# First sums among the last products in a one-core graph layer, statistics of two groups together, left parts spread late

## The chip, the cores and the metric

One NeuronCore of a Trainium2 chip runs the kernel. The metric is the device time of one execution in microseconds (us).

## The reference, cut to what matters

```python
h = jnp.maximum(layernorm(x), 0.0)                 # x: 2048 x 256, below "h" takes x's place
type_sum = adj @ h                                 # adj: 2048 x 2048 of zeros and ones
attn_a = sigmoid(concat([type_sum, h]) @ Wa.T + ba)
attn_b = sigmoid(concat([type_sum, h]) @ Wb.T + bb)
hh = h @ W_sa
s_left, s_right = hh @ a_sa[0, :256], hh @ a_sa[0, 256:]
scores = s_left[:, None] + s_right[None, :]
e = where(adj != 0, exp(-leaky_relu(scores, 0.01)), 0.0)
x_a = (e / (sum(e, axis=1) + 1e-5)) @ hh
x_b = adj @ (h @ W_gcnb) + b_gcnb
out = x + sigmoid(attn_a * x_a + attn_b * x_b)
```

## The kernel before, in words

The five engines have queues written out by hand; each runs its list in order and waits on semaphores. Precision is kept by splitting each float32 operand into a high part and a low part (the difference).

**The first part** makes two tables of 16 blocks of 128 nodes. x is loaded in five pieces. `measure` and `variance` (VectorE) give the statistics of a group of four blocks, `standard_deviation` (ScalarE) the root, `inverse_deviation` (VectorE) the factors. `normalise` writes the normalised blocks; for groups 2 and 3 POOL does all four. `turn_tokens` (TensorE, PE in the rows) transposes a group into PSUM banks 4 and 5, and `hidden_hi` (ScalarE) and `hidden_lo` (VectorE) write hnT. `h_products` and `g_products` make one unit each: six products into one of PSUM banks 0 to 3, taken by `h_high` or `g_high` (ScalarE), then `h_low` or `g_low` (VectorE). A unit's bank is free once the unit four places earlier has been taken by both. `g_high` also takes four columns `own`, with the left and right part of each node's score. `spread_left` (PE) transposes the left parts of a group across the partitions into bank 6, and `take_left` (ScalarE) copies them to `left_all`. PE's order puts group g's spread behind the first product of group g+1, and all 32 units and four spreads ahead of the first sum.

**The second part** goes through 8 row blocks of 256 rows and, in each, 8 tiles of 256 nodes: 64 tiles n. For a tile the work is, in this order: `argument` (VectorE, score from the turned adjacency and the left part), `leak` and `exponential` (ScalarE), `high_part` (VectorE, e_hi), `low_part` (POOL, e_lo), and `take_adj` (ScalarE, adjT). Then PE runs `sum_adj`, 8 products on the g table, and `sum_att`, 12 products on the h table. Tile t of any row block needs only node blocks 2t and 2t+1 of the tables. Row blocks 2k and 2k+1 need the left parts of group k. The even row blocks accumulate in banks 4 to 7, the odd ones in 0 to 3. Rings of six tiles hold score, adjT, e_hi and e_lo. The constants say how many tiles ahead of PE's tile n each engine's loop works: 5 for arguments, 4 for leaks, 3 for exponentials, 2 for the rest. Early in each row block the loops also finish the one before (`take_sums`, the gates, `blend`, `squash`, `finish`).

**Adjacency.** `load_piece` (POOL's queue) loads half a row block, four tiles, and casts it to bf16. `turn_piece` (SP's queue) transposes it in two DMAs.

The lists that the change touches are behind `standard_deviation(0)` on ScalarE (line 428 on), `measure(0, 1, 2, 3)` on VectorE and `keep_warm(WARM)` on PE (line 842 on), and POOL's from `normalise(0, 2)` on.

Of the kernel before, what the change touches and what calls it, by code (L numbers as in the profile page):

```python
# [4 lines left out]
P = 128  # L5


def graph_layer(nc, x, adj, w_sa, a_sa, w_gcnb, b_gcnb, wa, ba, wb, bb, out):
    f32, f32r, bf16 = mybir.dt.float32, mybir.dt.float32r, mybir.dt.bfloat16
    ALU, ACT = mybir.AluOpType, mybir.ActivationFunctionType  # L10
# [5 lines left out]
    DC = D // P  # L16
    JB = N // P
    GROUP = 4
    GROUPS = JB // GROUP
    GW = GROUP * P  # L20
# [22 lines left out]

    ARGUE, LEAK, RAISE, SPLIT = 5, 4, 3, 2
    SCORE_RING = 6
# [8 lines left out]
    ROW_A, ROW_WA, ROW_WB, GATE_ROWS = 0, 4, 8, 12  # L54
    X_LOADS = [GROUP // 2, GROUP // 2] + [GROUP] * (GROUPS - 1)
    UNIT_BANKS = 4
    UNITS = 2 * JB
# [3 lines left out]
    with ExitStack() as ctx:  # L61
# [61 lines left out]
        hnT_out = bank[4:6]  # L123
        spread_out = bank[6]
        w_saT_out = bank[6]
# [72 lines left out]
        def x_load(b):  # L198
            return next(i for i in range(len(X_LOADS)) if b < sum(X_LOADS[:i + 1]))

        def unit(j, g):

            return UNITS_A_GROUP * (j // GROUP) + GROUP * g + j % GROUP

# [65 lines left out]
        def _(pool):  # L270
# [14 lines left out]
            def normalise(g, *members):  # L285
                pool.wait_ge(rstd_ready, g + 1)
                if g >= 2:
                    pool.wait_ge(xn_turned, DC * (g - 1))
                for i in members:
                    b = g * GROUP + i  # L290
                    last = nc.gpsimd.tensor_scalar(xn[:, g % 2, i, :], x_sb[:, b, :], rstd[:, b:b + 1],  # L291
                                                   neg_mean_rstd[:, b:b + 1], ALU.mult, ALU.add)
                last.then_inc(xn_pool_ready, 1)
# [32 lines left out]
            split_w_cat(0, slice(0, D))  # L326
            split_w_cat(1, slice(D, CAT))
            normalise(1, 2, 3)
            pool.wait_ge(x_loaded[-1], 16)
            load_piece(0)  # L330
            normalise(2, *range(GROUP))
            load_piece(1)
            load_piece(2)
            normalise(3, *range(GROUP))
            for n in range(SPLIT):
# [15 lines left out]
        def _(act):  # L351
# [5 lines left out]

            def standard_deviation(g):
                act.wait_ge(var_ready, g + 1)
                tokens = slice(g * GROUP, (g + 1) * GROUP)  # L360
                nc.scalar.activation(std[:, tokens], mean_var[:, tokens, 1], ACT.Sqrt, bias=LN_EPS).then_inc(std_ready, 1)
# [29 lines left out]
            def take_left(g):  # L391
                act.wait_ge(left_spread, g + 1)
                nc.scalar.activation(left_all[:, g * GW:(g + 1) * GW], spread_out[:, :], ACT.Copy,  # L393
                                     scale=1.0 / LIFT).then_inc(left_ready, 1)
# [55 lines left out]
            g_high(2, 3)  # L450
            standard_deviation(2)
            h_high(4)
            take_left(0)
            h_high(5, 6, 7)
            g_high(4, 5)
            hidden_hi(2)
            g_high(6, 7)
            standard_deviation(3)
            h_high(8)
            nc.scalar.activation(warm[:, :], ident[:, 0:1], ACT.Exp)  # L460
            take_left(1)
            h_high(9, 10, 11)
            leak(0)
            g_high(8, 9)
            hidden_hi(3)
            g_high(10, 11)
            exponential(0)
            h_high(12)
            take_left(2)
            h_high(13)  # L470
            leak(1)
            h_high(14)
            exponential(1)
            h_high(15)
            g_high(12)
            leak(2)
            g_high(13)
            exponential(2)
            g_high(14, 15)
            take_adj(0)  # L480
            leak(3)
            take_adj(1)
            take_left(3)
            for n in range(ALL):
                s, t = divmod(n, TILES)
                if n + LEAK < ALL:
                    leak(n + LEAK)
                if s >= 1 and t == WEIGH:
                    gate_exponential(s - 1)
                if n + RAISE < ALL:  # L490
                    exponential(n + RAISE)
                if n + SPLIT < ALL:
                    take_adj(n + SPLIT)
                if s >= 1 and t == SQUASH:
                    squash(s - 1)
# [6 lines left out]
        def _(dve):  # L502
# [4 lines left out]

            def variance(g):
                dve.wait_ge(stats_ready, (g + 1) * GROUP)
                for b in range(g * GROUP, (g + 1) * GROUP):  # L510
                    last = nc.vector.bn_aggr(mean_var[:, b, :], stats[:, b, :])
                last.then_inc(var_ready, 1)

            def inverse_deviation(g):
                blocks = slice(g * GROUP, (g + 1) * GROUP)
                dve.wait_ge(std_ready, g + 1)
                nc.vector.reciprocal(rstd[:, blocks], std[:, blocks]).then_inc(inverse_ready, 1)
                dve.wait_ge(inverse_ready, g + 1)
                nc.vector.scalar_tensor_tensor(neg_mean_rstd[:, blocks], mean_var[:, blocks, 0], -1.0, rstd[:, blocks],  # L519
                                               ALU.mult, ALU.mult).then_inc(rstd_ready, 1)  # L520
# [123 lines left out]
            h_low(2, 3)  # L644
            measure(8, 9)
            g_low(0, 1)
            hidden_lo(1)
            g_low(2, 3)
            measure(10, 11)
            variance(2)  # L650
            h_low(4)
            inverse_deviation(2)
            h_low(5, 6, 7)
            measure(12)
            g_low(4, 5)
            hidden_lo(2)
            g_low(6, 7)
            measure(13, 14, 15)
            variance(3)
            h_low(8)  # L660
            inverse_deviation(3)
            argument(0)
            h_low(9, 10, 11)
            g_low(8, 9)
            hidden_lo(3)
            g_low(10, 11)
            argument(1)
            h_low(12, 13)
            high_part(0)
            h_low(14)  # L670
            argument(2)
            h_low(15)
            g_low(12)
            argument(3)
            high_part(1)
            g_low(13, 14, 15)
            argument(4)
            dve.wait_ge(bias_loaded, 48)
            for n in range(ALL):
                s, t = divmod(n, TILES)  # L680
# [31 lines left out]
        def _(pe):  # L712
# [64 lines left out]
            def g_products(*blocks):  # L777
                pe.wait_ge(w_cat_lo_ready, 2)
                for j in blocks:
                    product(unit(j, 1), CAT, tokens_of(j), (w_cat_hi, w_cat_lo))  # L780

            def spread_left(g):
                pe.wait_ge(own_ready, GROUP * (g + 1))
                if g >= 1:
                    pe.wait_ge(left_ready, g)
                for b in range(GROUP):
                    j = g * GROUP + b
                    last = nc.tensor.transpose(spread_out[:, b * P:(b + 1) * P],
                                               own[:, j, LEFT:LEFT + 1].broadcast_to([P, P]), ident[:, :])
                last.then_inc(left_spread, 1)  # L790

            def wait_accumulators(s, acc_kind, r):
                if s == 0:
                    pe.wait_ge(left_ready, GROUPS)
                    pe.wait_ge(hnT_lo_ready, DC * GROUPS)
                elif s == 1:
                    pe.wait_ge(unit_hi_taken, UNITS)
                    pe.wait_ge(unit_lo_taken, UNITS)
# [5 lines left out]
            def sum_adj(n, r):  # L804
                s, t = divmod(n, TILES)
                pe.wait_ge(adjT_ready, n + 1)
                if n == 0:
                    pe.wait_ge(unit_lo_taken, UNITS)
                    pe.wait_ge(unit_hi_taken, UNITS)
                    pe.wait_ge(consts_ready, 1)  # L810
# [10 lines left out]
            def sum_att(n, r):  # L821
# [17 lines left out]
                return last  # L839

            pe.wait_ge(ident_ready, 1)
            keep_warm(WARM)
# [14 lines left out]
            g_products(6, 7)  # L857
            h_products(8)
            spread_left(1)
            h_products(9, 10, 11)  # L860
            g_products(8, 9)
            turn_tokens(3)
            g_products(10, 11)
            h_products(12)
            spread_left(2)
            h_products(13, 14, 15)
            g_products(12, 13, 14, 15)
            spread_left(3)
            for n in range(ALL - CLOSING):
                for r in BOTH:  # L870
                    sum_adj(n, r)
                for r in BOTH:
                    last = sum_att(n, r)
                last.then_inc(tile_summed, 1)
            for r in BOTH:
# [28 lines left out]
```

## Time and profile before

| | us |
|---|---|
| median of 3 runs | 205.04 (205.01 to 207.07) |
| profiled execution | 208.56 |
| its span | 206.5 |
| PE busy | 194.6 (94%) |
| VectorE (DVE) busy | 178.7 (87%) |
| ScalarE (ACT) busy | 154.6 (75%) |
| POOL busy | 138.7 (67%) |
| mean granted PE clock | 0.981 |

Times in rows are microseconds from the start of the span. PE rows show a product's whole passage, so starts, not durations, give its pace. A row with x4 merges four instructions. The bracket at a row's end is the idle time of that engine just before, and what ended it. The busy time of a VectorE instruction includes time in which it waits for a port.

### The profile page before, as it was taken

What the parts mean: (1) busy time and instruction counts of PE and PEld (TensorE: products, weight loads), DVE (VectorE), ACT (ScalarE), POOL (GpSimd) and SP (SyncE); (2) the same over time, 40 slices, a digit from 0 to 9 for tenths busy, and PEclk for the clock granted to TensorE, in tenths of its full rate; (3) what the DMA queues carried; (4) which work ended last, traced back from release to release, by engine and by line L of the source; (5) the groups of instructions that cost most, each with busy time, mean ns of one, the idle gap of its engine ahead of it and who ended that gap; (6) DMA issues with size and microseconds to landing.
All of it is one profiled execution on the core that took longest, in us unless ns stands there. A gap on an engine that the chain in (4) does not pass through costs nothing.

```text
span 206.5 us, 4438 instructions
## 1 busy us (share of the span) xinstructions
PE 194.6 (94%) x1563; PEld 191.7 (93%) x1563; DVE 178.7 (87%) x324; ACT 154.6 (75%) x349; POOL 138.7 (67%) x118
## 2 busy tenths in 40 slices
PE   7998997949999999999999999999999999999991
PEld 7888986939999999999999999999999999999991
DVE  1689686885882999999999999999999999999773
ACT  2645759899998778797789669976988697879210
POOL 1441613248974759985998599679858994998650
PEclk9999999985999999999999999999999999999998
DMA  5907699205578527584766467556865676210011
GB/s 172 333 7 115 120 143 200 63 0 80 127 101 154 104 52 101 114 146 105 102 152 105 102 102 166 93 112 106 164 122 92 123 153 104 52 51 3 2 51 51
DMA packets 43485, 21.91 MB, mean 106 GB/s; under 512 B 34620, under 2 KB 39368, under 8 KB 43464
## 3 DMA queue, kind: packets, MB, share of 16 engines
q0 software_dynamic: 4352, 8.39, 28.3%
q1 hardware_dynamic: 38656, 13.11, 25.9%
q8 instruction: 12, 0.20, 0.4%
q10 hardware_dynamic: 456, 0.14, 0.3%
q14 instruction: 9, 0.07, 0.2%
HBM read 19.54 MB, written 2.10 MB: 105 GB/s over the span
## 4 chain that ended last, share of the span: by engine, by line
PE 83%; DVE 5%; ACT 5%; issue 4%; POOL 2%; POOLq 0%; DVEq 0%
PE bank L816 15%; PE bank L817 15%; PE bank L830 15%; PE bank L832 15%; PE bank L831 15%; PE bank L762 3%; PE bank L715 3%; POOL xn L291 1%; PE bank L751 1%; ACT score L401 1%; DVE stats L506 1%; ACT h_hi L382 1%; DVE hnT_lo L533 1%; ACT L460 1%; ACT left_all L393 1%
## 5 line engine op out<-in xcount | busy, mean ns | idle before, releaser
L310 POOL TENSOR_TENSOR e_lo<-score,e_hi 128x512 fp32r<-128x512 f32 x64 | 101.8, 1592 | 40.0 <-DVE e_hi L566 39.4
L566 DVE CAST e_hi<-score 128x512 fp32r<-128x512 f32 x64 | 70.6, 1105 | 4.0 <-ACT score L407 3.1
L830 PE MATMUL bank<-h_hi,e_hi 128*128 128x258 f32 x256 | 73.1, 286 | 0.0
L832 PE MATMUL bank<-h_hi,e_lo 128*128 128x258 f32 x256 | 72.8, 284 | 0.0
L831 PE MATMUL bank<-h_lo,e_hi 128*128 128x256 f32 x256 | 72.5, 283 | 0.0
L401 ACT ACTIVATE score<-score,own 128x256 f32<-128x256 f32 x128 | 58.4, 507 | 16.8 <-DVE score L559 15.3
L816 PE MATMUL bank<-g_hi,adjT 128*128 128x258 f32 x256 | 65.4, 287 | 2.1 <-ACT left_all L393 2.1
L817 PE MATMUL bank<-g_lo,adjT 128*128 128x258 f32 x256 | 65.3, 286 | 0.0
L559 DVE SCALAR_TENSOR_TENSOR score<-adj_turned,left_all 128x512 f32<-128x512 bf16 x64 | 53.1, 832 | 0.0
L816 PEld LDWEIGHTS bank<-g_hi,adjT 128*128 128x128 f32 x256 | 49.5, 193 | 2.3 <-ACT adjT L414 2.3
L817 PEld LDWEIGHTS bank<-g_lo,adjT 128*128 128x128 f32 x256 | 49.4, 193 | 0.0
L831 PEld LDWEIGHTS bank<-h_lo,e_hi 128*128 128x128 f32 x256 | 49.1, 192 | 0.0
L832 PEld LDWEIGHTS bank<-h_hi,e_lo 128*128 128x128 f32 x256 | 49.0, 191 | 0.0
L830 PEld LDWEIGHTS bank<-h_hi,e_hi 128*128 128x128 f32 x256 | 48.8, 191 | 0.0
L414 ACT ACTIVATE adjT<-adj_turned 128x512 fp32r<-128x512 bf16 x64 | 39.7, 621 | 0.2 <-PE bank L832 0.2
L407 ACT ACTIVATE score<-score 128x512 f32<-128x512 f32 x64 | 39.8, 622 | 0.0
L291 POOL TENSOR_SCALAR xn<-x_sb,rstd,neg_mean_rstd 128x256 f32<-128x256 f32 x11 | 6.5, 599 | 18.0 <-DVE neg_mean_rstd L519 18.0
L426 ACT ACTIVATE sig<-mixed 128x512 f32<-128x512 f32 (+1 forms) x9 | 5.3, 585 | 14.9 <-DVE mixed L622 14.9
L283 POOL DMA_DIRECT2D adj_cast<-in_adj_dram x16 | 12.2, 764 | 0.0
L762 PE MATMUL bank<-w_cat_hi,hnT_hi 128*128 128x262 f32 x32 | 9.6, 301 | 1.6 <-ACT h_hi L382 1.3
L571 DVE TENSOR_TENSOR conv<-bank,b_all 128x258 f32<-128x258 f32 x16 | 6.2, 416 | 5.2 <-PE bank L817 5.2
L762 PE MATMUL bank<-w_sa_hi,hnT_hi 128*128 128x256 f32 x32 | 9.5, 296 | 1.1 <-issue 0.8
(71 smaller groups left out, 213.5 us busy)
## 6 DMA issues: line engine op xcount, KB each, us to landing
adj_cast<-in_adj_dram POOLq DMA_DIRECT2D x16, 512.0 KB, 6.0
out_dram<-y SPq DMA_DIRECT2D x7, 256.0 KB, 2.4
x_sb<-in_x_dram SPq DMA_DIRECT2D x3, 512.0 KB, 6.5
x_sb<-in_x_dram SPq DMA_DIRECT2D x2, 256.0 KB, 3.3
adj_turned<-adj_cast SPq DMA_TRANSPOSE x32, 2.8
w_sa_sb<-in_L_gnn_W_sa_dram SPq DMA_DIRECT2D x1, 256.0 KB, 4.1
w_cat<-in_L_gnn_W_gcnb_dram SPq DMA_DIRECT2D x1, 256.0 KB, 4.6
out_dram<-y SPq DMA_DIRECT2D x2, 128.0 KB, 1.7
```

The source lines that it names most:

```text
L310: nc.gpsimd.tensor_tensor(e_lo[:, n % RING], score[:, n % SCORE_RING], e_hi[:, n % RING].bitcast(f32), ALU.subtract).then_inc(e_lo_ready, 1)
L401: last = nc.scalar.activation(score[:, n % SCORE_RING, b, :], score[:, n % SCORE_RING, b, :], ACT.Prelu, bias=own[:, j, RIGHT:RIGHT + 1], ...
L407: nc.scalar.activation(score[:, n % SCORE_RING], score[:, n % SCORE_RING], ACT.Exp, scale=-1.0).then_inc(e_ready, 1)
L414: nc.scalar.activation(adjT[:, n % RING], turned(n), ACT.Copy).then_inc(adjT_ready, 1)
L559: nc.vector.scalar_tensor_tensor(score[:, n % SCORE_RING], turned(n), 0.0, left, ALU.is_equal, ALU.add).then_inc(arg_ready, 1)
L566: nc.vector.tensor_copy(e_hi[:, n % RING], score[:, n % SCORE_RING]).then_inc(e_hi_ready, 1)
L762: last = nc.tensor.matmul(unit_bank(u)[:, 0:width], lhs[:, c, :], rhs[:, c, :], start=c == 0 and i == 0, stop=c == DC - 1 and i == 2)
L816: nc.tensor.matmul(adj_acc[s % 2][r][:, 0:SUM], a, g_hi[:, j, :], start=j == 0, stop=False)
L817: last = nc.tensor.matmul(adj_acc[s % 2][r][:, 0:SUM], a, g_lo[:, j, :], start=False, stop=j == JB - 1)
L830: nc.tensor.matmul(acc[:, 0:SUM], hi, h_hi[:, j, :], start=j == 0, stop=False)
L831: nc.tensor.matmul(acc[:, 0:D], hi, h_lo[:, j, :], start=False, stop=False)
L832: last = nc.tensor.matmul(acc[:, 0:SUM], lo, h_hi[:, j, :], start=False, stop=j == JB - 1)
```

## The change

PE's order: the products of groups 2 and 3 are interleaved with the first six tiles, group 3 makes its g units first, and three of the four spreads follow tile 5, each with a bank of its own. `sum_adj` of the first row block waits for the units of its own tile. ScalarE and VectorE get matching lists. Groups 2 and 3 share one run of statistics: eight aggregates, one root, one pair of factors. Arguments run 4 tiles ahead instead of 5, leaks 3 instead of 4, and in ScalarE's loop `take_adj` stands ahead of `exponential`. The first two adjacency pieces are loaded earlier, the third behind the normalisations. The Exp table is loaded behind the shared root.

```diff
-ARGUE, LEAK, RAISE, SPLIT = 5, 4, 3, 2
+ARGUE, RAISE, SPLIT = 4, 3, 2
 SCORE_RING = 6
...
 X_LOADS = [GROUP // 2, GROUP // 2] + [GROUP] * (GROUPS - 1)
+RUNS = [range(0, GROUP), range(GROUP, 2 * GROUP), range(2 * GROUP, JB)]
 UNIT_BANKS = 4
...
 hnT_out = bank[4:6]
-spread_out = bank[6]
+spread_out = [bank[6], bank[0], bank[1], bank[2]]
 w_saT_out = bank[6]
...
+def run_of(g):
+    return min(g, len(RUNS) - 1)
 def unit(j, g):
-    return UNITS_A_GROUP * (j // GROUP) + GROUP * g + j % GROUP
+    first = 0 if j // GROUP < GROUPS - 1 else 1
+    return UNITS_A_GROUP * (j // GROUP) + (0 if g == first else GROUP) + j % GROUP
...
     def normalise(g, *members):
-        pool.wait_ge(rstd_ready, g + 1)
+        pool.wait_ge(rstd_ready, run_of(g) + 1)
         if g >= 2:
...
     split_w_cat(1, slice(D, CAT))
+    pool.wait_ge(x_loaded[2], 16)
+    load_piece(0)
     normalise(1, 2, 3)
     pool.wait_ge(x_loaded[-1], 16)
-    load_piece(0)
+    load_piece(1)
     normalise(2, *range(GROUP))
-    load_piece(1)
+    normalise(3, *range(GROUP))
     load_piece(2)
-    normalise(3, *range(GROUP))
     for n in range(SPLIT):
...
-    def standard_deviation(g):
-        act.wait_ge(var_ready, g + 1)
-        tokens = slice(g * GROUP, (g + 1) * GROUP)
+    def standard_deviation(run):
+        act.wait_ge(var_ready, run + 1)
+        tokens = slice(RUNS[run].start, RUNS[run].stop)
         nc.scalar.activation(std[:, tokens], mean_var[:, tokens, 1], ACT.Sqrt, bias=LN_EPS).then_inc(std_ready, 1)
...
         act.wait_ge(left_spread, g + 1)
-        nc.scalar.activation(left_all[:, g * GW:(g + 1) * GW], spread_out[:, :], ACT.Copy,
+        nc.scalar.activation(left_all[:, g * GW:(g + 1) * GW], spread_out[g][:, :], ACT.Copy,
                              scale=1.0 / LIFT).then_inc(left_ready, 1)
...
     g_high(2, 3)
-    standard_deviation(2)
     h_high(4)
     take_left(0)
-    h_high(5, 6, 7)
+    h_high(5, 6)
+    standard_deviation(2)
+    nc.scalar.activation(warm[:, :], ident[:, 0:1], ACT.Exp)
+    h_high(7)
     g_high(4, 5)
     hidden_hi(2)
-    g_high(6, 7)
-    standard_deviation(3)
+    g_high(6)
+    leak(0)
+    g_high(7)
+    exponential(0)
     h_high(8)
-    nc.scalar.activation(warm[:, :], ident[:, 0:1], ACT.Exp)
-    take_left(1)
-    h_high(9, 10, 11)
-    leak(0)
-    g_high(8, 9)
+    take_adj(0)
+    h_high(9)
+    leak(1)
+    h_high(10, 11)
     hidden_hi(3)
-    g_high(10, 11)
-    exponential(0)
+    exponential(1)
+    g_high(8)
+    leak(2)
+    g_high(9)
+    take_adj(1)
+    exponential(2)
+    leak(3)
+    g_high(10)
+    take_adj(2)
+    g_high(11)
+    exponential(3)
+    leak(4)
+    g_high(12)
+    take_adj(3)
+    g_high(13)
+    exponential(4)
+    leak(5)
+    g_high(14)
+    take_adj(4)
+    g_high(15)
+    exponential(5)
+    leak(6)
     h_high(12)
-    take_left(2)
+    take_adj(5)
     h_high(13)
-    leak(1)
+    exponential(6)
+    leak(7)
     h_high(14)
-    exponential(1)
+    take_adj(6)
     h_high(15)
-    g_high(12)
-    leak(2)
-    g_high(13)
-    exponential(2)
-    g_high(14, 15)
-    take_adj(0)
-    leak(3)
-    take_adj(1)
-    take_left(3)
-    for n in range(ALL):
+    exponential(7)
+    leak(8)
+    take_adj(7)
+    exponential(8)
+    for g in range(1, GROUPS):
+        take_left(g)
+    for n in range(6, ALL):
         s, t = divmod(n, TILES)
-        if n + LEAK < ALL:
-            leak(n + LEAK)
+        if n + RAISE < ALL:
+            leak(n + RAISE)
         if s >= 1 and t == WEIGH:
             gate_exponential(s - 1)
+        if n + SPLIT < ALL:
+            take_adj(n + SPLIT)
         if n + RAISE < ALL:
             exponential(n + RAISE)
-        if n + SPLIT < ALL:
-            take_adj(n + SPLIT)
         if s >= 1 and t == SQUASH:
...
-    def variance(g):
-        dve.wait_ge(stats_ready, (g + 1) * GROUP)
-        for b in range(g * GROUP, (g + 1) * GROUP):
+    def variance(run):
+        dve.wait_ge(stats_ready, RUNS[run].stop)
+        for b in RUNS[run]:
             last = nc.vector.bn_aggr(mean_var[:, b, :], stats[:, b, :])
...
-    def inverse_deviation(g):
-        blocks = slice(g * GROUP, (g + 1) * GROUP)
-        dve.wait_ge(std_ready, g + 1)
+    def inverse_deviation(run):
+        blocks = slice(RUNS[run].start, RUNS[run].stop)
+        dve.wait_ge(std_ready, run + 1)
         nc.vector.reciprocal(rstd[:, blocks], std[:, blocks]).then_inc(inverse_ready, 1)
-        dve.wait_ge(inverse_ready, g + 1)
+        dve.wait_ge(inverse_ready, run + 1)
         nc.vector.scalar_tensor_tensor(neg_mean_rstd[:, blocks], mean_var[:, blocks, 0], -1.0, rstd[:, blocks],
...
     h_low(2, 3)
-    measure(8, 9)
-    g_low(0, 1)
+    measure(8)
+    g_low(0)
+    measure(9)
+    g_low(1)
     hidden_lo(1)
-    g_low(2, 3)
-    measure(10, 11)
+    measure(10)
+    g_low(2)
+    measure(11)
+    g_low(3)
+    measure(12, 13)
+    h_low(4)
+    measure(14, 15)
+    h_low(5)
     variance(2)
-    h_low(4)
+    h_low(6)
     inverse_deviation(2)
-    h_low(5, 6, 7)
-    measure(12)
+    h_low(7)
     g_low(4, 5)
     hidden_lo(2)
-    g_low(6, 7)
-    measure(13, 14, 15)
-    variance(3)
+    argument(0)
+    g_low(6)
+    argument(1)
+    g_low(7)
     h_low(8)
-    inverse_deviation(3)
-    argument(0)
-    h_low(9, 10, 11)
-    g_low(8, 9)
+    argument(2)
+    h_low(9)
+    high_part(0)
+    h_low(10, 11)
     hidden_lo(3)
-    g_low(10, 11)
-    argument(1)
-    h_low(12, 13)
-    high_part(0)
+    argument(3)
+    g_low(8)
+    high_part(1)
+    g_low(9)
+    argument(4)
+    g_low(10)
+    high_part(2)
+    g_low(11)
+    argument(5)
+    g_low(12)
+    high_part(3)
+    g_low(13)
+    argument(6)
+    g_low(14)
+    high_part(4)
+    g_low(15)
+    argument(7)
+    h_low(12)
+    high_part(5)
+    h_low(13)
+    argument(8)
     h_low(14)
-    argument(2)
+    high_part(6)
     h_low(15)
-    g_low(12)
-    argument(3)
-    high_part(1)
-    g_low(13, 14, 15)
-    argument(4)
+    argument(9)
+    high_part(7)
     dve.wait_ge(bias_loaded, 48)
-    for n in range(ALL):
+    for n in range(6, ALL):
         s, t = divmod(n, TILES)
...
         pe.wait_ge(w_cat_lo_ready, 2)
+        pe.wait_ge(hnT_hi_ready, DC * (blocks[0] // GROUP + 1))
+        pe.wait_ge(hnT_lo_ready, DC * (blocks[0] // GROUP + 1))
         for j in blocks:
...
         if g >= 1:
-            pe.wait_ge(left_ready, g)
+            pe.wait_ge(unit_hi_taken, UNITS)
+            pe.wait_ge(unit_lo_taken, UNITS)
         for b in range(GROUP):
             j = g * GROUP + b
-            last = nc.tensor.transpose(spread_out[:, b * P:(b + 1) * P],
+            last = nc.tensor.transpose(spread_out[g][:, b * P:(b + 1) * P],
                                        own[:, j, LEFT:LEFT + 1].broadcast_to([P, P]), ident[:, :])
...
         if s == 0:
-            pe.wait_ge(left_ready, GROUPS)
+            pe.wait_ge(left_ready, 1)
             pe.wait_ge(hnT_lo_ready, DC * GROUPS)
         elif s == 1:
+            pe.wait_ge(left_ready, GROUPS)
             pe.wait_ge(unit_hi_taken, UNITS)
...
         pe.wait_ge(adjT_ready, n + 1)
+        if s == 0:
+            units = [unit(TB * t + TB - 1, g) for g in range(2)]
+            pe.wait_ge(unit_hi_taken, max(units) + 1)
+            pe.wait_ge(unit_lo_taken, max(units) + 1)
         if n == 0:
-            pe.wait_ge(unit_lo_taken, UNITS)
-            pe.wait_ge(unit_hi_taken, UNITS)
             pe.wait_ge(consts_ready, 1)
...
+    def sum_tile(n):
+        for r in BOTH:
+            sum_adj(n, r)
+        for r in BOTH:
+            last = sum_att(n, r)
+        last.then_inc(tile_summed, 1)
     pe.wait_ge(ident_ready, 1)
...
     g_products(6, 7)
-    h_products(8)
-    spread_left(1)
-    h_products(9, 10, 11)
+    h_products(8, 9, 10, 11)
+    turn_tokens(3)
     g_products(8, 9)
-    turn_tokens(3)
+    sum_tile(0)
     g_products(10, 11)
-    h_products(12)
-    spread_left(2)
-    h_products(13, 14, 15)
-    g_products(12, 13, 14, 15)
-    spread_left(3)
-    for n in range(ALL - CLOSING):
-        for r in BOTH:
-            sum_adj(n, r)
-        for r in BOTH:
-            last = sum_att(n, r)
-        last.then_inc(tile_summed, 1)
+    sum_tile(1)
+    g_products(12, 13)
+    sum_tile(2)
+    g_products(14, 15)
+    sum_tile(3)
+    h_products(12, 13)
+    sum_tile(4)
+    h_products(14, 15)
+    sum_tile(5)
+    for g in range(1, GROUPS):
+        spread_left(g)
+    for n in range(6, ALL - CLOSING):
+        sum_tile(n)
     for r in BOTH:
...
             sum_adj(n, r)
```

## Rows read from the trace of the kernel before

**Rows 1.** The page, its clock strip in forty slices, tenths of full rate.

```profile
PEclk9999999985999999999999999999999999999998
```

**Rows 2.** Windows by stretch: us, busy of each engine, granted clock, DMA share, GB/s.

```profile
46.00:51.80 5.80, 5.78 (x27) 5.80 (x28) 3.33 (x7) 5.80 (x14) 5.05 (x5) 0.50 0.55 77
```

**Rows 3.** PE timeline: start, us, engine, line, operation, count, [idle before, releaser].

```profile
23.99 1.09 PE L751 MATMUL bank<-ident,xn 128*128 128x128 f32 x8 [0.28 <-POOL xn L291]
...
26.70 0.36 PE L762 MATMUL bank<-w_sa_hi,hnT_hi 128*128 128x256 f32 x1
...
32.29 0.36 PE L762 MATMUL bank<-w_cat_hi,hnT_hi 128*128 128x262 f32 x1 [1.30 <-ACT h_hi L382]
...
39.09 0.28 PE L762 MATMUL bank<-w_cat_hi,hnT_hi 128*128 128x262 f32 x1
...
40.54 0.28 PE L762 MATMUL bank<-w_cat_hi,hnT_hi 128*128 128x262 f32 x1
...
46.02 0.56 PE L816 MATMUL bank<-g_hi,adjT 128*128 128x258 f32 x1 [2.14 <-ACT left_all L393]
...
67.84 0.28 PE L816 MATMUL bank<-g_hi,adjT 128*128 128x258 f32 x1
...
185.18 0.28 PE L816 MATMUL bank<-g_hi,adjT 128*128 128x258 f32 x1
```

**Rows 4.** VectorE timeline, 19 to 37 us, same columns.

```profile
19.24 0.74 DVE L506 BATCH_NORM_STATS2 stats<-x_sb 128x6 f32<-128x256 f32 x2
20.02 0.38 DVE L511 BATCH_NORM_AGGREGATE mean_var<-stats 128x2 f32<-128x6 f32 x4
...
25.31 1.29 DVE L533 SCALAR_TENSOR_TENSOR hnT_lo<-bank,hnT_hi 128x512 fp32r<-128x512 f32 x2 [0.66 <-ACT hnT_hi L376]
...
31.72 1.09 DVE L541 TENSOR_TENSOR h_lo<-bank,h_hi 128x256 fp32r<-128x256 f32 x3 [0.95 <-ACT h_hi L382]
...
36.47 0.68 DVE L559 SCALAR_TENSOR_TENSOR score<-adj_turned,left_all 128x512 f32<-128x512 bf16 x1
```

**Rows 5.** ScalarE timeline, 24 to 48 us, same columns.

```profile
24.68 1.09 ACT L376 ACTIVATE hnT_hi<-bank 128x512 fp32r<-128x512 f32 x2 [0.48 <-PE bank L751]
...
29.43 1.28 ACT L460 ACT_TABLE_LOAD   x1
30.73 0.20 ACT L460 ACTIVATE warm<-ident 128x1 f32<-128x1 f32 x1
...
31.31 0.93 ACT L382 ACTIVATE h_hi<-bank 128x256 fp32r<-128x256 f32 x3
...
45.63 0.94 ACT L401 ACTIVATE score<-score,own 128x256 f32<-128x256 f32 x2
...
47.46 0.93 ACT L401 ACTIVATE score<-score,own 128x256 f32<-128x256 f32 x2
```

**Rows 6.** POOL timeline, 21 to 55 us, same columns.

```profile
21.76 2.17 POOL L291 TENSOR_SCALAR xn<-x_sb,rstd,neg_mean_rstd 128x256 f32<-128x256 f32 x4 [5.42 <-DVE neg_mean_rstd L519]
...
51.67 1.68 POOL L310 TENSOR_TENSOR e_lo<-score,e_hi 128x512 fp32r<-128x512 f32 x1 [0.36 <-DVE e_hi L566]
53.71 1.68 POOL L310 TENSOR_TENSOR e_lo<-score,e_hi 128x512 fp32r<-128x512 f32 x1 [0.36 <-DVE e_hi L566]
```

**Rows 7.** The first `take_sums` on VectorE, and POOL's e_lo(11), e_lo(57), e_lo(59).

```profile
66.14 0.89 DVE L571 TENSOR_TENSOR conv<-bank,b_all 128x258 f32<-128x258 f32 x2 [3.75 <-PE bank L817]
...
67.66 1.66 POOL L310 TENSOR_TENSOR e_lo<-score,e_hi 128x512 fp32r<-128x512 f32 x1 [3.44 <-DVE e_hi L566]
...
183.01 1.74 POOL L310 TENSOR_TENSOR e_lo<-score,e_hi 128x512 fp32r<-128x512 f32 x1
...
187.23 1.68 POOL L310 TENSOR_TENSOR e_lo<-score,e_hi 128x512 fp32r<-128x512 f32 x1 [0.44 <-DVE e_hi L566]
```

**Rows 8.** The page's DMA issues: KB each, us to landing.

```profile
adj_cast<-in_adj_dram POOLq DMA_DIRECT2D x16, 512.0 KB, 6.0
...
adj_turned<-adj_cast SPq DMA_TRANSPOSE x32, 2.8
```

## The prediction

> **What bounds the kernel now.** I read the page first: TensorE (PE) is busy nearly everywhere, and its clock dips in two of the forty slices, to 8 and 5 tenths [rows 1]. The PE timeline then shows where it is not busy: 1.30 us before 32.29, waiting for ScalarE evictions, and 2.14 us before the first tile at 46.02, waiting for the last spread of left parts [rows 3]. After 46.02 no PE row has an idle time. But 46.02 to 51.8 runs at clock 0.50, the 1.2 GHz level, after the engine had stood nearly still [rows 2]. 27 products start in those 5.8 us, 0.214 us apart, where full rate gives 0.120, so the low clock costs 27 x 0.094 = 2.5 us. At full rate a tile (20 products) takes (185.18 - 67.84)/49 = 2.395 us; 67.84 starts tile 8, 185.18 tile 57 [rows 3].
>
> The second thing to see is how close the producers are. VectorE writes e_hi(n), POOL e_lo(n), and they take turns: e_lo starts are 2.04 us apart [rows 6]. With the block-end work it is more: e_lo(11) starts at 67.66 and e_lo(59) at 187.23, 119.57 us for six row blocks, so 19.93 us each against PE's 8 x 2.395 = 19.16 [rows 3, 7]. The lead shrinks by 0.77 us a block. e_lo(11) ends at 69.32 and is wanted at 67.84 + 3 x 2.395 + 8 x 0.12 = 75.99, lead 6.7; e_lo(57) ends at 184.75 and is wanted at 185.18 + 0.96 = 186.14, lead **1.4 us**. VectorE waits for PE only at the first `take_sums` (66.14, idle 3.75) [rows 7]. So PE may be moved ahead of the producers by 1.4 us and no more.
>
> **The statistics (both groups together).** Before, blocks 8 to 11 were done first: four aggregates at 20.02, four normalisations on POOL 21.76 to 23.93, turn at 23.99 [rows 4, 6, 3]. Now measure(12..15), four at 0.37 = 1.4 us [rows 4], h_low(4) and h_low(5) (0.34 each) and eight aggregates (0.76 instead of 0.38) stand ahead of the root. ScalarE goes through h_high(6) first. By hand: measures and h_low(4, 5) 19.98 to 22.0, aggregates to 22.8, root to 23.05, VectorE's h_low(6), reciprocal and mean to 23.5, POOL to 25.75, turn_tokens(2) at 25.8: **+1.8 us**. h(8) started 2.71 us after the turn (26.70 - 23.99), set by hnT_lo [rows 3, 4]; it does again, 28.5. PE idles about 2.2 us from 23.5 on. The removed second root, aggregate and wait for group 3 cost nothing, they lay beside PE.
>
> **The table load** for Exp moves from 29.43 to just behind the root, 23.05 to 24.35, with h_high(7), g_high(4, 5) queued behind it to 25.5; hidden_hi(2) wants ScalarE only at 25.8 + 0.69 = 26.5, and g(7) waits for h_low(7), 25.2, while PE comes to it at 27.4. Cost nothing, with 1.0 us of cover. The row shows 1.28 us, with the next activation starting 1.30 after it [rows 5]. The Trainium skill ("ScalarE: Activation LUTs", What ACT_TABLE_LOAD costs) says that a drain of about 1.38 us comes on top; by that the ScalarE queue ends near 26.9 and the sum would be 0.4 us worse. The trace shows no such time, and the row decides.
>
> **Transfers.** load_piece(0) moves ahead of normalise(1), issued near 12.3; POOL is idle there. load_piece(1) follows at 15.5, load_piece(2) at 28.0 behind both normalisations. SP turns piece 0 near 18.3 and it is there by 24 (6.0 and 2.8 us to landing, two issues) [rows 8]; argument(0) wants it at 28.4. Pieces 1 and 2 are wanted near 37 and 53. All hidden; without cover each microsecond late would be one lost ahead of tile 0.
>
> **The interleaved stretch, followed.** Units: products 0.73 each (two in 1.45), h_low and g_low 0.34, argument 0.60 between starts (0.68 by the row), h_high and g_high about 0.3 (three in 0.93), a leak, exponential and take_adj together 1.83, hidden_lo two in 1.2 [rows 3, 4, 5]. After hidden_lo(2), argument(0) holds g_low(6) to 29.3, and leak(0), waiting for it, holds g_high(7): g_low(7) ends 30.65, so h(11) starts 0.15 late, 30.75. turn_tokens(3) is then at 31.4, its normalisation long done at 28.0. ScalarE has exponential(0), h_high(8), take_adj(0), h_high(9), leak(1), h_high(10, 11) in front of hidden_hi(3): 33.3 to 34.35, hidden_lo(3) to 35.2. PE finished g(9) at 33.75 and waits: 1.55 us, for the accumulators are hnT's banks. e_lo(0) (34.3) and adjT(0) (31.7) are earlier. **Tile 0 at 35.3.**
>
> From there each pair of products and one tile take 1.46 + 2.40 = 3.86 us, while a tile costs ScalarE 1.83 + 0.7, VectorE about 0.6 + 0.4 + 0.7, POOL 1.7. high_part(n) stands behind the low parts of the pair before last, which gives e_lo(3) near 44.9 for a want at 47.8: covers of about 3 us. The new waits on units in `sum_adj` are for evictions finished earlier. PE work from h(8) on: 16 products 11.7, turn 0.8, three spreads 1.1, eight tiles 19.2, some restarts 0.1: 32.9. 28.5 + 32.9 + 0.15 + 1.55 = **63.1** for tile 8, against 67.84: PE gains **4.7 us**. The spreads are late, but left parts of group 1 are first wanted by argument(16), after tile 8; take_left(1..3), 1.6 us on ScalarE, push exponential(9) to about 61.1, within 0.2 us of where POOL is ready for it; I count 0.2.
>
> **The producers in it.** high_part(6) stands behind h_low(14), which PE allows near 54.5. Then e_hi and e_lo alternate at 2.04: e_hi(10) ends near 63.4, argument(13) 0.6, `take_sums` near 64.1, past PE's own 61.3, so it is no longer PE that holds them. e_lo(11) starts 1.5 to 1.7 later: 65.7 against 67.66, a gain of **2.0 us**. From there the order of work is the same. PE may gain 2.0 + 1.4 = **3.4 us**; the other 1.3 come back as PE waits for e_lo in the last row blocks. The path behind the last product is the same 4 us.
>
> The profiled execution is 208.56 us with a span of 206.5; by the sum it becomes 205.2 and 203.1. It stands 3.5 us above the median 205.04. It has the 2.5 us of low clock in it, and the timed runs may not have all of that (they differ by 2.0 us among themselves). Between the ends, 2.5 in the median too (gain 3.4) and nothing (0.9), no row decides; I take the middle: 2.15 us, **202.9 us**.
>
> **Rivals.** PE alone sets the end (the producers keep up, say because e_hi and e_lo overlap better where POOL was late): gain 4.7, 201.6 with the same middle. For it: both have slack inside the stretch; against it: the strict 2.04 of [rows 6]. Chance 0.15.
>
> The clock falls in the new idle time before 25.8. The fall before went with an idle 2.14, the same length, but there PE had stood idle shortly before as well; here it works on both sides, and the 1.30 before 32.29 did nothing [rows 1 to 3]. If it falls, turn and g(6, 7) take twice their time, +1.7 us: 204.6. Chance 0.2.
>
> The timed runs of before carry no low-clock loss: gain 0.9, 204.1, chance 0.25. The forecast proper has 0.3.
>
> Slower: the arguments run four tiles ahead instead of five, leaks three instead of four. If VectorE then waits for an exponential in each row block, that wait adds to the 19.93 seven times, since the producers set the end. It decides from 0.5 us a block (7 x 0.5 = 3.5 eats the gain) and at 0.9 gives 208. Against it: from argument(n+4) to e_hi(n+4) lie 4.1 us, and leak, take_adj and exponential need 1.9 of them. Chance 0.1, where half reaches 1% slower.
>
> **The numbers.** 1% is 2.05 us, what a measurement can tell. Faster by more (under 202.99): forecast 0.2 of its 0.3, PE alone 0.15, and 0.1 from the clock cases where the median carried the full 2.5: 0.45. Slower by more: 0.07, half of the last rival and 0.02 for a clock that falls twice. Within: 0.48. Range: from 201.0 (PE alone; or the full 3.4 and a shorter wait) to 205.1 (clock falls and the runs carried none).
>
> **What would show it.** turn_tokens(2) at 25.8; tile 0 at 35.3 after 1.5 us idle for hnT_lo; tile 8 near 63.1; PE clock 1.0 throughout; `take_sums` no longer waiting for PE; PE idle near the end for VectorE or POOL, 1.3 us. It is wrong if the first three hold but PE waits earlier, or if no e_lo wait comes at all.

## The result, and the profile after

| us | before | after |
|---|---|---|
| the runs shown ahead of the prediction | 205.04 (3) | |
| median of all runs | 207.35 (20, 204.95 to 208.35) | 204.99 (20, 204.61 to 205.5) |
| profiled execution | 208.56 | 205.34 |
| its span | 206.5 | 203.3 |
| mean granted PE clock of it | 0.981 | 0.996 |

The ratio is 0.9927, interval 0.9904 to 0.9949; the longest executions of the kernel before, above 1.5% over its shortest, are left out of it. So the change is faster by 0.7%, inside the 1% for which I had 0.48. The sum was made for the profiled execution and said 205.2 with a span of 203.1; measured are 205.34 and 203.3. The median that I derived from it, 202.9, is 2.1 us too low.

A part of the difference between two profiled executions is scatter at their start: the tokens of group 1 are turned at 15.59 in the kernel before and at 15.22 here, and between 14.86 and 15.78 in the versions below, each of which has the list of its kernel up to there.

PE timeline of the changed kernel (start, us, engine, line, operation, count, idle before), answering to [rows 3]; L805 turns tokens, L877 starts a tile:

```profile
25.13 1.09 PE L805 MATMUL bank<-ident,xn 128*128 128x128 f32 x8 [1.77 <-POOL xn L297]
...
27.84 0.35 PE L816 MATMUL bank<-w_sa_hi,hnT_hi 128*128 128x256 f32 x1 [0.17 <-issue]
...
31.00 1.03 PE L805 MATMUL bank<-ident,xn 128*128 128x128 f32 x8
...
34.50 0.36 PE L877 MATMUL bank<-g_hi,adjT 128*128 128x258 f32 x1 [1.01 <-ACT g_hi L396]
```

Tile 0 starts at 34.50 where I had 35.3, tile 8 at 62.26 where I had 63.1 and the kernel before 67.84. The stretch that ran at the low clock in [rows 2] is at full rate; 6.0 us of it hold 53 products, where 27 lay in 5.8 us:

```profile
45.70:51.70 6.00, 6.00 (x53) 6.00 (x52) 4.38 (x8) 4.80 (x14) 2.29 (x2) 1.00 0.41 92
```

The first `take_sums` and its neighbour a row block later on VectorE, then e_lo(11), e_lo(57) and e_lo(59) on POOL, answering to [rows 7]:

```profile
63.30 0.74 DVE L601 TENSOR_TENSOR conv<-bank,b_all 128x258 f32<-128x258 f32 x2
...
83.25 0.75 DVE L601 TENSOR_TENSOR conv<-bank,b_all 128x258 f32<-128x258 f32 x2
...
65.24 1.41 POOL L316 TENSOR_TENSOR e_lo<-score,e_hi 128x512 fp32r<-128x512 f32 x1
...
180.30 1.73 POOL L316 TENSOR_TENSOR e_lo<-score,e_hi 128x512 fp32r<-128x512 f32 x1
...
184.51 1.67 POOL L316 TENSOR_TENSOR e_lo<-score,e_hi 128x512 fp32r<-128x512 f32 x1 [0.44 <-DVE e_hi L596]
```

No idle time stands before `take_sums` any more; VectorE no longer waits for PE. A row block takes the producers 83.25 - 63.30 = 19.95 us. e_lo(11) ended 2.7 us earlier (69.32 to 66.65). PE gained 5.6 us at tile 8 and gave 1.75 back. Products at full rate start 0.12 us apart; the starts of the sums stand over 0.2 us apart at six places, from 142 us on, each where the products on a tile's e_hi begin. The third place, on PE:

```profile
162.18 0.39 PE L891 MATMUL bank<-h_hi,e_hi 128*128 128x258 f32 x1 [0.18 <-POOL e_lo L316]
162.40 0.28 PE L892 MATMUL bank<-h_lo,e_hi 128*128 128x256 f32 x1
```

The last product starts at 198.03 against 201.86, 3.8 us earlier; the execution is 3.2 us shorter. The other 0.6 us lie behind the last product, where 4.64 us remained before (206.5 - 201.86) and 5.27 remain now. In the kernel before, VectorE's last piece of work begins with `den` and waits for PE:

```profile
202.18 0.16 DVE L598 TENSOR_SCALAR den<-bank 128x1 f32<-128x1 f32 x1 [0.37 <-PE bank L832]
```

In the changed kernel the first `den` waits for POOL's last work (`x_sb`, behind the last e_lo), and the second follows on VectorE's own work 1.0 us behind PE's last product, without a wait:

```profile
197.02 0.16 DVE L628 TENSOR_SCALAR den<-bank 128x1 f32<-128x1 f32 x1 [0.51 <-POOL x_sb L354]
...
199.04 0.15 DVE L628 TENSOR_SCALAR den<-bank 128x1 f32<-128x1 f32 x1
```

So the end itself is now set by POOL and VectorE, and no longer by PE.

### The profile page after: what moved, and what is told of

Same layout as the page of the kernel before. It is cut to its first block, busy times and chain, and to the rows that moved or that the text cites. A ratio compares the mean times of both kernels' runs of the same rounds, so it can differ in the third digit from the quotient of the medians.

```text
span 203.3 us, 4459 instructions
## 1 busy us (share of the span) xinstructions
PE 192.4 (95%) x1563; PEld 189.2 (93%) x1563; DVE 179.6 (88%) x322; ACT 153.8 (76%) x348; POOL 136.9 (67%) x118
## 4 chain that ended last, share of the span: by engine, by line
PE 64%; issue 12%; POOL 10%; DVE 8%; ACT 4%; POOLq 1%; DVEq 0%
PE bank L891 12%; PE bank L893 11%; PE bank L892 11%; PE bank L877 11%; PE bank L878 11%; POOL e_lo L316 6%; PE bank L816 4%; PE bank L769 3%; DVE e_hi L596 2%; POOL xn L297 1%; DVE hnT_lo L563 1%; DVE score L589 1%; ACT hnT_hi L383 1%; POOLq L62 1%; ACT h_hi L389 1%
## 5 line engine op out<-in xcount | busy, mean ns | idle before, releaser
L316 POOL TENSOR_TENSOR e_lo<-score,e_hi 128x512 fp32r<-128x512 f32 x64 | 100.5, 1570 | 44.2 <-DVE e_hi L596 42.9
L596 DVE CAST e_hi<-score 128x512 fp32r<-128x512 f32 x64 | 68.5, 1071 | 1.9 <-ACT score L414 1.9
L877 PE MATMUL bank<-g_hi,adjT 128*128 128x258 f32 x256 | 64.3, 283 | 1.0 <-ACT g_hi L396 1.0
L878 PE MATMUL bank<-g_lo,adjT 128*128 128x258 f32 x256 | 64.2, 283 | 0.0
L589 DVE SCALAR_TENSOR_TENSOR score<-adj_turned,left_all 128x512 f32<-128x512 bf16 x64 | 57.7, 902 | 0.0
L877 PEld LDWEIGHTS bank<-g_hi,adjT 128*128 128x128 f32 x256 | 48.4, 189 | 1.2 <-issue 1.2
L892 PEld LDWEIGHTS bank<-h_lo,e_hi 128*128 128x128 f32 x256 | 48.5, 190 | 0.0
L878 PEld LDWEIGHTS bank<-g_lo,adjT 128*128 128x128 f32 x256 | 48.3, 189 | 0.0
L571 DVE TENSOR_TENSOR h_lo<-bank,h_hi 128x256 fp32r<-128x256 f32 x16 | 6.5, 414 | 5.3 <-ACT h_hi L389 5.2
L327 POOL TENSOR_TENSOR y<-sig,x_sb 128x512 f32<-128x512 f32 x7 | 10.1, 1447 | 0.1
```

The costliest lines, as they stand in the source:

```text
L316: nc.gpsimd.tensor_tensor(e_lo[:, n % RING], score[:, n % SCORE_RING], e_hi[:, n % RING].bitcast(f32), ALU.subtract).then_inc(e_lo_ready, 1)
L589: nc.vector.scalar_tensor_tensor(score[:, n % SCORE_RING], turned(n), 0.0, left, ALU.is_equal, ALU.add).then_inc(arg_ready, 1)
L596: nc.vector.tensor_copy(e_hi[:, n % RING], score[:, n % SCORE_RING]).then_inc(e_hi_ready, 1)
L877: nc.tensor.matmul(adj_acc[s % 2][r][:, 0:SUM], a, g_hi[:, j, :], start=j == 0, stop=False)
L878: last = nc.tensor.matmul(adj_acc[s % 2][r][:, 0:SUM], a, g_lo[:, j, :], start=False, stop=j == JB - 1)
L892: nc.tensor.matmul(acc[:, 0:D], hi, h_lo[:, j, :], start=False, stop=False)
```

## The experiments

My theory after the result (A in the expectations): the sum holds for one execution, and only my step from the profile to the median fell, because executions of the kernel before differ in their clock. The rival (B): a profile costs time of its own. C: the order of the first sums is worth 0.9 us by itself, once the clock is held. For where the end is set, D says VectorE and POOL, E says PE. The diffs are cut to the lines that matter.

**The kernel before again**, unchanged.

> The kernel before, unchanged, to read the time of each execution beside its granted clock. Theory A: the executions differ by how long PE ran at the low clock ahead of tile 3 and by nothing else; a profile costs 0.3 us at most. Then the mean clock and the time go together, near 205.0 at a clock of 1.00 and near 208 at 0.98, and the changed kernel's 20 executions (204.6 to 205.5) answer to the first. Theory B: the profile itself costs 1 to 3 us: then the time differs at the same clock.

Its 12 executions and the 32 of the reference beside them, 44 in all, by mean granted clock:

| clock | executions | us, lowest, median, highest |
|---|---|---|
| 1.000 | 4 | 204.97, 205.18, 205.98 |
| 0.986 to 0.992 | 26 | 206.46, 206.64, 207.65 |
| 0.978 to 0.983 | 14 | 207.61, 208.18, 208.82 |

Three steps, each with its clock. 17 more executions, taken beside the later experiments, fall into the same three: 2 at 205.2, 9 from 206.4 to 206.8, 6 from 207.5 to 209.1. Theory A: the profiled execution (208.56 at 0.981) belongs to the third, and two of the three runs I was shown (205.04, 205.01) have the length of the first. That was chance: 5 of the 20 in the result's table have it, and 11 of all 81. B is out: every one of these executions has a recorded clock and span, and its time goes with the clock. Within a step up to 1.2 us are left (205.98 and 207.65) which the clock does not explain. The window of its profile, as in [rows 2]:

```profile
45.70:51.70 6.00, 5.92 (x27) 5.95 (x28) 3.53 (x7) 6.00 (x14) 5.25 (x5) 0.50 0.53 78
```

**The kernel before, its idle time filled.**

```diff
+            fill(7, 3)      # products of hnT and w_sa_hi into bank 4, whose first sum overwrites them
             spread_left(3)
+            fill(15, 3)
...
```

> The kernel before with 7 idle products of 256 columns ahead of the last spread and 15 ahead of tile 0, into a bank that the first sum overwrites, so that PE is busy where it stood still; no value changes. Theory A: the clock does not fall, every execution lies within 0.5 us of 205.0 (ratio 0.985 to 0.992 to the mixture of before), and the change brings nothing more than that: the order of the first sums is worth 0 once the clock is held. Theory C: the order is worth 0.9 us by itself as in the sum, then this one stands at 205.9 against 205.0 of the changed kernel.

Measured 205.85 (12 runs, 205.23 to 207.36), ratio 0.9962 (0.9930 to 0.9995). Every clock is 0.994 or more, and the window holds 50 products:

```profile
45.70:51.70 6.00, 5.98 (x50) 6.00 (x51) 3.53 (x7) 6.00 (x15) 5.25 (x5) 1.00 0.54 81
```

So the fall came with PE's idle time before tile 0, and work there prevents it. The first eight tiles take 19.26 us (45.72 to 64.98) against 21.82 in the kernel before (46.02 to 67.84): the low clock cost 2.56 us there, where I had 2.5.

A's "within 0.5 us of 205.0 in every execution" fell. C's 205.9 came, with some luck: the 12 times form two groups at the same full clock, seven from 205.23 to 205.87 (their median 205.54) and five from 206.59 to 207.36. What makes the five longer is not known. The changed kernel is 0.86 us below the median, 0.55 below that of the seven, and 0.5 lie between the two profiled executions (205.84 and 205.34); the intervals of the two ratios overlap (0.9930 to 0.9995 and 0.9904 to 0.9949). So the order of the first sums is worth 0.5 to 0.9 us, and not surely 0.9.

A transfer comes late here that the low clock had covered:

```profile
63.28 0.89 DVE L571 TENSOR_TENSOR conv<-bank,b_all 128x258 f32<-128x258 f32 x2 [0.32 <-PE bank L822]
...
68.83 0.69 DVE L559 SCALAR_TENSOR_TENSOR score<-adj_turned,left_all 128x512 f32<-128x512 bf16 x1 [2.08 <-DMA adj_turned<-adj_cast]
...
84.25 0.74 DVE L571 TENSOR_TENSOR conv<-bank,b_all 128x258 f32<-128x258 f32 x2
```

The first `take_sums` is at 63.28, as in the changed kernel (63.30), but the next is 1.0 us later (84.25 against 83.25), behind a wait of 2.08 for a turned adjacency piece. It does not show in the time: no gap between PE's sums reaches 0.2 us, and the chain of work that ended last runs on PE up to 156 us and on VectorE and POOL from there. Tile 8 starts at 64.98 and the last product at 199.0, 1.0 us behind the changed kernel's; the end is set as in that one, by `den` behind POOL's `x_sb` (197.53 against 197.02).

**The product conv * gate on ScalarE.**

```diff
-                    gate_conv(s - 1)                     # VectorE
+                if s >= 1 and t == BLEND:                # ScalarE, behind exponential
+                    scale_conv(s - 1)                    # two activations, scale=gate
```

> The changed kernel with conv * gate of the row blocks but the last moved from VectorE (two instructions, 0.61 us a row block) to ScalarE, behind the exponential of the same tile. Theory D: VectorE and POOL set the end, at 19.93 us a row block against PE's 19.16; then a row block takes them 19.3, the six waits of PE from 142 us on (1.75 us in all) go, and the time falls by 1.4 to 1.8 us to about 203.4. Theory E: PE sets the end, its small waits are noise: then at most 0.3 us.

Measured 205.66 (12 runs, 205.46 to 206.04): its median is 0.7 above the changed kernel's, neither D's number nor E's. The edit did not relieve VectorE; it made it wait:

```profile
91.93 0.88 DVE L660 SCALAR_TENSOR_TENSOR mixed<-bank,att_scale,conv_gated 128x256 f32<-128x256 f32 x2 [0.66 <-ACT conv_gated L431]
```

0.61 us of work went and 0.66 us of waiting came, the first time 0.85. The last product starts at 199.15 instead of 198.03. VectorE's path got a tenth of a microsecond a row block longer (20.06 against 19.92 between `take_sums`), and the gaps ahead of e_hi grew with it, which speaks for D. But 0.6 us of the 1.1 come from another engine, late in the run:

```profile
191.00 0.40 PE L884 MATMUL bank<-g_hi,adjT 128*128 128x258 f32 x1 [0.41 <-ACT adjT L421]
```

ScalarE, which has the added work, is late with an adjT there, and PE sets the end of this execution. The test was badly made.

**The same product folded into the tanh.** The edit in formulas:

```text
-  one_plus = exp_neg + 1;  att_scale = gate0 * inv_den;  conv_gated = conv * gate1
-  mixed = att * att_scale + conv_gated;  sig = tanh(0.5 * mixed)
+  one_plus = 2 * exp_neg + 2;  att_scale = gate0 * inv_den * one_plus1
+  mixed = att * att_scale + conv;        sig = tanh(gate1 * mixed)      # gate is halved
```

> The changed kernel without the product conv * gate: the gate becomes the scale of the tanh on ScalarE, so VectorE does 0.61 us less a row block and waits for nobody new. Theory D (VectorE and POOL set the end from 142 us on): 19.3 to 19.4 us a row block, PE's six waits go, the time falls by 1.5 to 1.8 us to about 203.4. Theory E (PE sets the end): within 0.3 us of 205.0.

Measured 202.9 (5 runs, 202.75 to 203.56), ratio to the kernel before 0.9833 (0.9799 to 0.9867). `take_sums` on VectorE:

```profile
62.96 0.74 DVE L605 TENSOR_TENSOR conv<-bank,b_all 128x258 f32<-128x258 f32 x2
...
82.58 0.75 DVE L605 TENSOR_TENSOR conv<-bank,b_all 128x258 f32<-128x258 f32 x2
```

19.62 us a row block, where I had 19.3 to 19.4; the time fell by 2.1, where I had 1.5 to 1.8. PE's gaps behind tile 8 are gone and its last product starts at 195.93, 2.10 earlier. D: 1.75 us of gaps went, and the other 0.35 is this execution's earlier start (group 1 turned at 14.88 instead of 15.22, tile 8 at 61.91). The profiled execution is 2.6 us shorter (202.75); the rest lies behind the last product, 4.87 us there instead of 5.27.

**The same fold in the filled kernel before.**

> The same edit in the filled kernel before, where PE starts tile 8 at 65.0 instead of 62.3 and never waits afterwards. Theory D: nothing to win, the time stays that of before_filled (205.2 to 205.9 in its undisturbed executions). So the same edit is worth 1.7 us in the one and 0 in the other. Theory E would give both the same.

Measured 205.5 (12 runs, 205.0 to 205.84), the same as the seven shorter runs of the filled kernel (median 205.54); the profiled executions are 205.70 and 205.84, the last products at 199.09 and 199.00. The edit is worth 2.1 us where PE starts tile 8 at 62 and nothing that shows where it starts at 65: with the fold, `den` waits for PE again at the end. VectorE waits 3.8 us for a turned adjacency piece in this trace, and PE has the lead to cover it: no gap between its sums is over 0.2 us. So E is out for the changed kernel. This is what the order of the first sums did: it moved PE from just behind the producers' limit to beyond it.

**The statistics apart again** in the changed kernel, each root ahead of the Exp table.

```diff
-    RUNS = [range(0, GROUP), range(GROUP, 2 * GROUP), range(2 * GROUP, JB)]
+    RUNS = [range(i * GROUP, (i + 1) * GROUP) for i in range(GROUPS)]
...             # roots, aggregates and low parts in ScalarE's and VectorE's lists to match
```

> The changed kernel with the statistics of groups 2 and 3 apart again, each root ahead of the Exp table. Theory D: turn_tokens(2) starts near 23.6 instead of 25.1, everything behind it 1.5 us earlier on PE and on VectorE and POOL alike, the end too: 203.5. If PE's 1.8 us idle before the turn had been hidden (theory E), the time stays 205.0.

Measured 205.27 (9 runs, 205.0 to 205.53), no gain, where D had 203.5. turn_tokens(2) did start at 23.15, 2.0 us earlier, but tile 0 at 34.35 instead of 34.50, and this execution turned group 1 0.32 us earlier (14.90): nothing was won. ScalarE there:

```profile
23.34 1.28 ACT L463 ACT_TABLE_LOAD   x1
24.63 0.20 ACT L463 ACTIVATE warm<-ident 128x1 f32<-128x1 f32 x1
24.74 0.36 ACT L389 ACTIVATE h_hi<-bank 128x256 fp32r<-128x256 f32 x1
```

g(7) waits 0.73 us for the low part of that h block, and the evictions of hnT start at 25.64, against 25.82 in the changed kernel. With the roots apart, the table load is the wait: it ends at 24.62, and h_high(7), g_high(4, 5) and the evictions of hnT queue behind it. Both halves of the chain have to move together:

**Statistics apart, second root and table load behind hidden_hi(2).** ScalarE's list against the run above; leak(0), exponential(0), take_adj(0), leak(1) and the first two arguments also stand one or two places later:

```diff
-            h_high(5, 6)
-            standard_deviation(3)
-            nc.scalar.activation(warm[:, :], ident[:, 0:1], ACT.Exp)
-            h_high(7)
+            h_high(5, 6, 7)
             g_high(4, 5)
             hidden_hi(2)
+            standard_deviation(3)
+            nc.scalar.activation(warm[:, :], ident[:, 0:1], ACT.Exp)
...
```

> The changed kernel with the statistics of groups 2 and 3 apart, and the second root and the Exp table load moved behind the hnT evictions of group 2, where own statistics alone gained 0.15 us because the load (1.3 us) held h_high(7) and with it g(7). By hand: turn_tokens(2) 23.2, tile 0 near 31.5 to 32 instead of 34.5. PE and the producers both move by 2.5 to 3 us if theory D holds for the start as well: about 202.4. If the first sums are held by adjacency or by the exponentials instead, tile 0 moves and the end does not.

Measured 203.63 (6 runs, 203.51 to 203.87), ratio 0.9861 (0.9831 to 0.9890), where I had 202.4. Tile 0 at 32.67, not 31.5 to 32: 1.8 us, not 3. `take_sums` is at 61.48, 1.8 earlier, the last product at 196.28, 1.75 earlier, and PE has the same gaps as in the changed kernel (1.8 us in all). This execution turned group 1 at 14.86, 0.36 us earlier, so the edit's own share is 1.4 to 1.5 us at either end, and the medians differ by 1.36. What the start gains, the end gains.

**Both edits.**

> Both edits. Theory D: the two gains add, 205.0 - 2.6 - 1.7 = 200.7. If a new wait takes over (adjacency pieces turned too late for argument(8) or argument(16)), it shows as VectorE waiting for the turned adjacency, and the sum stops near 202.

Measured **201.65** (6 runs, 201.31 to 202.27), ratio 0.9759 (0.9726 to 0.9791), the fastest version here, where I had 200.7 because I had each gain too large. The sum of the measured gains is 1.36 + 2.09 = 3.45 and 3.34 came; VectorE never waits for adjacency. The profiled execution is the longest of the six (202.27); it turned group 1 at 15.78 and started tile 0 at 33.58, 17.8 us behind that, as in the run above (14.86 and 32.67).

## Why the prediction was right or wrong, point by point

- **The bound.** Right. The lead of 1.4 us at e_lo(57) was read from the trace before, and PE gave back 1.75 us once it was ahead of it. The row block of the producers stayed at 19.9, so the shorter look-ahead of arguments and leaks cost nothing that shows: VectorE waits for an exponential three times, 1.9 us in all, the last time at 65.73, and in no later row block. The slower rival is out, and so is "PE alone sets the end": PE waits from 142 us on.
- **Statistics.** Said +1.8 us for turn_tokens(2). 25.13 against 23.99 is 1.1; in this execution the tokens of group 1 are turned 0.37 us earlier, so about 1.5. The eight aggregates took 0.63, not 0.76. The gap before it is 1.77 long, not 2.2.
- **The table load.** I costed it at nothing, with 1.0 us of cover. With the late turn that is right: hnT_hi waits 0.99 us for PE. What I did not see is that the cover is the delay of the statistics itself; undoing that delay alone won nothing. The trace again shows the next activation 1.30 us after the load's start (22.38 and 23.68). The drain that the Trainium skill names ("ScalarE: Activation LUTs", What ACT_TABLE_LOAD costs) does not show here either.
- **The interleaved stretch.** Tile 0 was 0.8 us earlier than in my walk and the wait ahead of it 1.01 instead of 1.55. The bracket names g_hi, but by the code tile 0 does not wait for that one; it waits for hnT_lo, whose two pieces ran from 33.07 to 34.36. The covers of about 3 us held, PE had no wait between tiles 0 and 8. Tile 8: 62.26 against 63.1. PE's gain at tile 8 was 5.6, where I had 4.7.
- **The producers.** `take_sums` 63.3 against 64.1, e_lo(11) starting at 65.24 against 65.7. Gain 2.4 instead of 2.0 (by its end 2.7).
- **The clock.** It did not fall in the new idle time of the profiled execution. Nineteen of the 20 have a mean of 0.993 to 1.000; one has 0.989, with 205.5 us, and no trace.
- **The sum for the profiled execution.** 3.4 us; measured 3.2. That it is so close is partly luck, since errors cancel. The producers gained 2.7 us and not 2.0 (e_lo(57) starts at 180.30 against 183.01), PE's last product 3.8. But "the path behind the last product is the same 4 us" was wrong: it was 4.64 and became 5.27, because that path now hangs on POOL's last work and not on PE. And 0.37 us of the 3.2 are the earlier start.
- **The step that failed** is the one from there to the median: "It stands 3.5 us above the median 205.04 ... the timed runs may not have all of that ... I take the middle: 2.15 us, 202.9 us". I treated 205.04 as the kernel's time and carried the 3.5 us over to the changed kernel as well, as if the profile or the chance of the day would be the same there. The runs show that the 3.5 us were no offset of the profile but the distance between two kinds of execution: 3.0 us lie between the first and the third step of the table, 2.56 of them measured as low clock over the first eight tiles, and the changed kernel, which has no such step, stands only 0.35 us above its median in its own profile. The 2.15 us were taken off 205.04, which by its length had none of that loss in it to give back. With the profile's own sum as the forecast of the time, 205.2, I should have been 0.2 us off. I had written that two runs at 205.0 and one at 207.1 differ by 2.0 us, and did not draw from it that the shorter ones could already be free of the loss.
- **The rival "no low-clock loss in the timed runs", gain 0.9.** It was right about two of the three runs shown, and its 204.1 is nearer than my 202.9, but still 0.9 us too low: 205.04 became 204.99. For a full-rate execution of the kernel before (205.18, median of 4) the gain is about 0.2; against the filled one it is 0.5 to 0.9. Why the filled kernel is no faster than those four is not settled: a full-rate execution of the unfilled kernel was not profiled.

## What to carry to other kernels

A sum made against a profile forecasts that execution. Before it is carried over to a median, ask whether the change removes what made this execution long; if it does, the distance to the median is part of the gain and not an offset that stays. When the engine on the path is moved ahead, read first how far its suppliers' period and lead let it go: here 19.93 us against 19.16 and 1.4 us of lead said where PE would wait, and the next gain was on the supplier. Follow the supplier's path to the very end as well: once it leads, what stands behind the last product is no longer what stood there before.

## What the runs showed of the hardware

The three steps of the kernel before, 205.2, 206.6 and 208.2 us, were not expected: the same program comes out with a mean clock of 1.00, 0.988 or 0.981, and 1.5 us between neighbours. Only executions of the third step were profiled; in both, the granted clock was 0.50, the 1.2 GHz level, from 45.0 us, in the idle time before tile 0, to 51.8. 22 products of 256 columns in that idle time kept all 12 executions at 0.994 or more, and all 12 with the fold as well. An idle time of 1.77 us between dense products, in the changed kernel, brought no fall in the trace; one of its 20 executions has a mean of 0.989, the others 0.993 or more.
